# Gathers in threes, casts half a unit later, two units loaded instead of made

### What does this kernel compute?

```python
e = stack([tbl_f[ids[:, f]] for f in range(32)], axis=1)      # (2048, 32, 16)
x0 = xk = e
for W in (W0, W1, W2):                                        # (32, h, 64)
    xk = relu(einsum('bmd,bhd,mhk->bkd', x0, xk, W))
    outs.append(sum(xk, axis=2))
h = concatenate(outs + [dense_ctx], axis=1)                   # (2048, 208)
h = relu(h @ W_top1 + b_top1)                                 # 512
h = relu(h @ W_top2 + b_top2)                                 # 256
y = h @ W_top3
```

### Which lines change?

Units 18 and 22 leave the set of units that are made on chip, so their `kept` tiles are loaded (by ScalarE's DMA queue, six units ahead). The high cast of a block stands at (first - 3, 3) instead of (first - 3, 1), the middle cast at (first - 2, 1) instead of (first - 3, 3). The x1 step of the block before stands at (first - 3, 3) in both. GpSimd's gathers are regrouped: up to three at a time, all behind products of layer 1; its folds and splits stand between them in a new order.

```diff
-MADE_LATER = {2, 4, 6, 8, 10, 12, 14, 16, 18, 20, 22, 24, 28}
+MADE_LATER = {2, 4, 6, 8, 10, 12, 14, 16, 20, 24, 28}
@@ stages()
         if s >= TURNED:
-            put(first - 3, 1, "high", s)
-            put(first - 3, 3, "mid", s)
+            put(first - 3, 3, "high", s)
+            put(first - 2, 1, "mid", s)
@@ gpsimd
             gather(2, 3, 6)
-            after(1, 3, 2, 6, 8)
+            after(1, 2, 2, 6, 8)
+            after(1, 3, 3, 0, 2)
             split_turned(2)
-            after(1, 4, 3, 0, 2)
-            after(1, 5, 3, 2, 4)
-            after(2, 0, 3, 4, 5)
-            after(1, 6, 3, 5, 7)
-            after(2, 1, 3, 7, 8)
-            fold_z12(0)
+            after(1, 4, 3, 2, 5)
+            after(1, 5, 3, 5, 8)
+            after(1, 6, 4, 0, 2)
             split_turned(3)
-            after(1, 7, 4, 0, 2)
-            after(2, 2, 4, 2, 3)
-            after(1, 8, 4, 3, 5)
-            after(2, 3, 4, 5, 6)
-            after(1, 9, 4, 6, 8)
-            after(2, 4, 5, 0, 1)
+            fold_z12(0)
+            after(1, 7, 4, 2, 5)
+            after(1, 8, 4, 5, 8)
             fold_z12(1)
-            after(1, 10, 5, 1, 3)
+            after(1, 9, 5, 0, 3)
             split_rest(4)
-            after(2, 5, 5, 3, 4)
+            after(1, 10, 5, 3, 4)
             split_low(4)
             after(1, 11, 5, 4, 6)
             fold_z3(0)
             after(1, 12, 5, 6, 8)
-            after(1, 13, 6, 0, 2)
-            fold_z12(2)
-            after(2, 8, 6, 2, 3)
-            split_rest(5)
-            after(1, 14, 6, 3, 4)
-            split_low(5)
-            fold_z3(1)
-            after(1, 15, 6, 4, 5)
-            after(2, 10, 6, 5, 6)
-            after(1, 16, 6, 6, 7)
-            after(2, 11, 6, 7, 8)
-            after(1, 17, 7, 0, 1)
-            fold_z12(3)
-            after(2, 12, 7, 1, 2)
-            split_rest(6)
-            after(1, 18, 7, 2, 3)
-            split_low(6)
-            fold_z3(2)
-            after(1, 19, 7, 3, 5)
-            after(2, 14, 7, 5, 6)
-            after(1, 20, 7, 6, 8)
+            for s in (6, 7):
+                n = 4 * s - 11
+                after(1, n, s, 0, 2)
+                fold_z12(s - 4)
+                after(1, n + 1, s, 2, 4)
+                split_rest(s - 1)
+                gather(s, 4, 5)
+                split_low(s - 1)
+                after(1, n + 2, s, 5, 6)
+                fold_z3(s - 5)
+                after(1, n + 3, s, 6, 8)
             fold_z12(4)
```

More of the change, by code:

```diff
@@ L455, in _ @@
             gather(2, 3, 6)
-            after(1, 3, 2, 6, 8)
+            after(1, 2, 2, 6, 8)
+            after(1, 3, 3, 0, 2)
             split_turned(2)
-            after(1, 4, 3, 0, 2)
-            after(1, 5, 3, 2, 4)
-            after(2, 0, 3, 4, 5)
-            after(1, 6, 3, 5, 7)
-            after(2, 1, 3, 7, 8)
-            fold_z12(0)
-            split_turned(3)
-            after(1, 7, 4, 0, 2)
-            after(2, 2, 4, 2, 3)
-            after(1, 8, 4, 3, 5)
-            after(2, 3, 4, 5, 6)
-            after(1, 9, 4, 6, 8)
-            after(2, 4, 5, 0, 1)
+            after(1, 4, 3, 2, 5)
+            after(1, 5, 3, 5, 8)
+            after(1, 6, 4, 0, 2)
+            split_turned(3)
+            fold_z12(0)
+            after(1, 7, 4, 2, 5)
+            after(1, 8, 4, 5, 8)
             fold_z12(1)
-            after(1, 10, 5, 1, 3)
+            after(1, 9, 5, 0, 3)
             split_rest(4)
-            after(2, 5, 5, 3, 4)
+            after(1, 10, 5, 3, 4)
             split_low(4)
```

### Where does the old version spend its time?

The page is one execution under the profiler, slowest core; times in us unless marked ns, Lnnn a source line. Parts: engine busy times, 40 slices in busy tenths (PEclk is TensorE's granted clock), DMA queues, the critical chain, the costliest instruction groups (busy, mean ns, idle before and its releaser), DMA issues.

```text
span 226.3 us, 2838 instructions; the slowest of 8 cores (219.4 to 226.3 us)
## 1 busy us (share of the span) xinstructions
PE 181.3 (80%) x1050; PEld 83.7 (37%) x1050; DVE 158.6 (70%) x94; ACT 99.8 (44%) x198; POOL 103.3 (46%) x145
## 2 busy tenths in 40 slices
PE   0016646998894979769975999899769999999995
PEld 0003322552551534124322433334233435753674
DVE  0445359449939959496958499969368999975920
ACT  2002633764272374477346666673176533213212
POOL 4877134324674546488248446750241401300940
PEclk9999996799999799999996999999958999999999
DMA  4966956937228029089249746497296880000000
GB/s 95 289 145 107 208 81 123 220 50 164 33 25 181 4 17 221 6 189 192 23 127 267 177 63 160 83 207 142 58 229 126 183 184 3 0 0 0 3 0 0
DMA packets 15168, 24.80 MB, mean 110 GB/s; under 512 B 10274, under 2 KB 11572, under 8 KB 12724
## 3 DMA queue, kind: packets, MB, share of 16 engines
q10 hardware_dynamic: 2242, 14.70, 28.7%
q1 hardware_dynamic: 10866, 9.41, 19.4%
q0 software_dynamic: 2048, 0.53, 3.5%
HBM read 24.10 MB, written 0.53 MB: 109 GB/s over the span
## 4 chain that ended last, share of the span: by engine, by line
DMA 30%; PE 25%; POOL 19%; DVE 12%; issue 9%; ACT 2%; SPq 1%; DVEq 0%
DMA emb<-in_table,idx 17%; PE accs L895 15%; POOL emb L383 12%; DVE prod L761 11%; DMA back<-x_rows 7%; DMA x_rows<-emb 5%; PE accs L891 3%; POOL left L407 2%; PE quad L907 2%; POOL x L412 2%; SPq L340 1%; POOL x L420 1%; PE quad L827 1%; PE acc L855 1%; ACT x L518 1%
## 5 line engine op out<-in xcount | busy, mean ns | idle before, releaser
L895 PE MATMUL accs<-prod,w2s 128*64 128x512 f32 x224 | 113.8, 614 | 4.4 <-DVE prod L761 4.4
L895 PE MATMUL accs<-prod,w1s 128*64 128x512 f32 x224 | 113.7, 613 | 0.1
L761 DVE TENSOR_TENSOR prod<-kept,quad 128x2048 f32<-128x2048 f32 x31 | 70.9, 2292 | 16.8 <-ACT quad L550 12.9
L383 POOL DMA_INDIRECT emb<-in_table,idx x64 | 60.9, 951 | 39.5 <-DVE prod L761 14.4
L761 DVE TENSOR_TENSOR prod<-kept,xp 128x2048 f32<-128x2048 f32 x29 | 66.3, 2287 | 12.0 <-ACT xp L574 9.9
L827 PE MATMUL quad<-x,select 128*64 128x512 bf16 x186 | 43.3, 436 | 26.6 <-DVE x L716 12.2
L895 PEld LDWEIGHTS accs<-prod,w1s 128*64 128x64 f32 x224 | 31.3, 142 | 34.6 <-issue 27.1
L530 ACT ACTIVATE sq<-quad 128x512 f32<-128x512 f32 x40 | 23.7, 598 | 41.4 <-PE quad L827 41.2
L539 ACT COPY kept<-quad 128x512 f32<-128x512 f32 x52 | 29.7, 586 | 24.7 <-PE quad L827 24.4
L895 PEld LDWEIGHTS accs<-prod,w2s 128*64 128x64 f32 x224 | 31.3, 142 | 11.0 <-DVE prod L761 6.6
L827 PEld LDWEIGHTS quad<-x,select 128*64 128x64 bf16 x186 | 13.3, 119 | 58.2 <-issue 31.2
(11 more groups left out here) (65 smaller groups left out, 108.6 us busy)
## 6 DMA issues: line engine op xcount, KB each, us to landing
kept<-x_rows ACTq DMA_DIRECT2D x26, 512.0 KB, 6.6
kept<-x_rows SPq DMA_DIRECT2D x10, 512.0 KB, 8.4
top<-in_top ACTq DMA_DIRECT2D x1, 1026.0 KB, 6.9
emb<-in_table,idx POOLq DMA_INDIRECT x64, 4.3
back<-x_rows SPq DMA_DIRECT2D x12, 64.0 KB, 2.9
select<-in_select SPq DMA_DIRECT2D x1, 544.0 KB, 8.0
all_in<-in_w_all SPq DMA_DIRECT2D x1, 512.0 KB, 5.3
w1s<-in_w SPq DMA_DIRECT2D x1, 512.0 KB, 9.2
```

What stands on the lines that cost most here:

```text
L383: pool.indirect_dma_start(emb[:, s, j, :], None, table, bass.IndirectOffsetOnAxis(ap=idx[:, J * s + j:J * s + j + 1].bitcast(U32), axis=0) ...
L761: nc.vector.tensor_tensor(products_of(layer, q), kept[:, q % KEPT, :, :], x.unsqueeze(1).to_broadcast([128, GT, BLK]), ALU.mult).then_inc( ...
L895: last = mm(accs[64 * (layer - 1):64 * layer, s % 2, :], wk[layer][:, t, :], made, start=t == 0, stop=t == 15)
```

### How long did it take before?

| what | value |
|---|---|
| measured time, median of 3 | 230.87 us (230.07 to 231.81) |
| profiled execution | 228.07 us |
| its span, slowest core (3) | 226.3 us (cores 219.4 to 226.3) |
| PE / DVE / ACT / POOL busy | 181.3 / 158.6 / 99.8 / 103.3 us |
| DMA moved | 24.80 MB, mean 110 GB/s |
| granted clock of core 3 | 0.955 |

### What was expected?

The prediction took each block's ring from block 4 on as the bound, with TensorE limiting what it gives back. Terms summed to 15.5 us, less 1; a little under half, 6.5 us, was counted, giving 224.5 us (219.5 to 230.0).

### What happened to the run time?

Slower: a run takes 1.9% more time than it did.

The changed kernel takes 234.88 us (median of 4, 233.62 to 236.83) where the kernel before takes 230.47 us (229.79 to 231.81): ratio 1.0191, 95% interval 1.0099 to 1.0283. So it is slower, by between 1 and 3%. The profiled execution took 234.13 us; its slowest core (5) has a span of 232.3 us, where core 3 had 226.3 us before.

The account below looks back on a forecast made before the run.

Parts of the forecast that it names:

- The ring through gather, store, bring-back and casts: Blocks from 4 on: last gather, store, bring-back and casts release the next block's first product; the last 50 us are TensorE's.
- Earlier gathers: Gathers of blocks 2, 3 and 4 issued earlier, under waits: 2.2, about 2.7 and 2.5 us; block 6 gains about 1.
- the whole sum: All gains together: upper sum 15.5 us, less 1 for the low part, of which a little under half, 6.5 us, was counted.
- The move of the casts: Middle cast placed after the activation releasing the next block's first product: about 2.0 us less wait, low part about 1 later.
- The saved 2.0 us: Subtraction and middle cast, about 2.0 us, leave the wait before the next block's first product in each stalled block.
- the cost of about 1 us: Each low part waits for the activation, about 1 us later; the sum was lowered by 1 us for it.
- Two made units fewer: 16 selector matmuls (3.7 us) leave TensorE and 8 copies (4.7 us) leave ScalarE; two 512 KB loads are added.
- the windows for the limit: TensorE, full from 128 to 160 and from 168 us on, was said to limit what the ring can give back.
- The strongest way to the other side: Loads of units 18 and 22 meet gathers and stores, stretching each ring 2 to 3 us: 233 us; slower had chance 0.10.

### Why was the prediction wrong?

The prediction was 224.5 us (219.5 to 230.0) with 0.74 on faster; 234.88 us were measured. The main cause of the loss is that the change puts large loads beside the small transfers that carry the ring of each block (last gather, store of the rows, bring-back, casts), in two ways. A load is two DMAs of 512 KB, the transfers of the ring have 64 KB each. The loads of units 18 and 22, no longer made on chip, lengthen the store of a block's gathered rows: with the new gathers and the old cast places, block 5's store took 2.5 us without them and 5.8 us with them (median of the cores). The later high cast lets ScalarE issue the loads of units 19, 23 and 27 before the cast has its rows, and they lengthen the bring-back from about 3 us to between 4 and 8 us. With the new gather order alone the kernel took 220.68 us beside 228.86 (0.9643); with the added loads too 0.9918; with the later casts instead 0.9989; with both 1.0191. By these ratios the loads cost 2.9% (0.9918 / 0.9643), the casts 3.6%, and both 5.7%. That is less than the 6.5% that the two would make if they multiplied, but the difference is within the intervals of these ratios. Either part was measured with the new gather order only.

- *The ring through gather, store, bring-back and casts bounds the stretch up to block 7's low part; TensorE bounds what follows.* Right. Over the eight kernels that were profiled the time from the end of that low part to the end of the span stayed between 57.6 and 60.4 us on every core, while the moment at which it ends went from 156.3 (gathers alone, median of the cores) over 163.5 (before) to 170.3 us (the change).
- *Earlier gathers give 2.2 + 2.7 + 2.5 us, and about 1 us in block 6.* Right in all, and not cut to half as the whole sum was: the terms make 7.4 us, with block 6 8.4, and the gather order alone gave 8.2 us (228.86 - 220.68). It is not shown term by term: the first two make 4.9 us, and block 3's first product started 6.3 us earlier with the gather order alone (88.9 instead of 95.2 us, medians of the cores).
- *The move of the casts costs nothing but about 1 us at the low part, and takes subtraction and middle cast, about 2.0 us, out of the wait in each stalled block.* This step failed: the loads that the move releases were put at nothing. It looked at what stands between high cast and x1 on ScalarE and not at what stands behind the high cast. In the kernel before, the wait for the returning rows was also a gate: the load of a block's last unit (19, 23 or 27) stood behind it. On core 3 the high cast began at 136.90 us and the load was issued at 136.96; after, on core 5, the load went out at 132.25 and the cast began at 141.47. The diff does not touch the line that places this load. When only these three loads were put behind the high cast again, the changed kernel went from 1.0191 to 0.9959, and the bring-backs went from about 6 to 2.9 us.
- *The saved 2.0 us themselves.* Not seen. With the added loads in both kernels, the first product of block 3 started at 88.5 us with the old and with the later casts by the median of the cores, and by their mean at 88.9 and 88.2 us. With the units made on chip and the three loads held back, the later casts gave 0.9764, beside 0.9643 for the old places. By the chain and the program order, which no run changes by themselves, the ring runs on through the low part, which releases TensorE's sums and stands before GpSimd's next gathers. From the start of the subtraction to the end of the low part of block 7 it took 3.0 us before and 3.9 us in every kernel that has the later casts: the cost of about 1 us had been forecast, but was charged only once though each ring pays it, and the gain that it was set against was not on the path.
- *Two made units fewer free 3.7 us of TensorE and 4.7 us of ScalarE.* The work did go (16 matmuls, 8 copies), but nothing of it was left in the time: with the gather order alone, adding the two loads in its place took the ratio from 0.9643 to 0.9918, and TensorE's wait for low parts from 1.8 to 10.3 us (mean of the cores; 18.9 us in the full change). The step took a full engine in the windows for the limit (full from 128 to 160 us of the kernel before, but for 136 to 144, where it was busy 7.18 of 8 us); it is full only as long as the ring delivers. The price on the other side was mis-sized as well: two 512 KB loads were counted, and four DMAs of 512 KB came (26.90 MB moved instead of 24.80).
- *The strongest way to the other side: the new loads stretch each ring by 2 to 3 us, 233 us.* That was the right mechanism for one half of the loss, and its size was roughly met in one block of three: with the gather order in both, the added loads made block 5's store 3.3 us longer and block 7's 0.9 us. Block 6's was already 4.6 us with the gather order alone (2.2 to 2.7 us on four cores, 6.6 to 8.0 us on four) and went to 4.9 us. The other half, the loads released by the later cast, is not in it, so that its 233 us lies near the measured 234.88 us is in part luck. Its weight of 0.10 was too low, since the trace of the kernel before already showed a store of 4.61 us and a gather landing of 5.58 us in busy stretches, against 2.2 us for a store in quiet ones.

The Trainium skill, "DMA: Bandwidth & Descriptors", section "Issuing engines are not separate DMA queues", says that DMAs started by the scalar, sync or gpsimd engine run on the same 16 DMA engines and interleave. The traces agree: with the load of unit 18 on ScalarE's queue issued ahead of block 5's 64 KB store on SyncE's queue, the store took 5.1 us, and with that load moved behind the high cast 2.2 us (medians of the cores; the other three loads stood behind the high cast in both kernels).

The granted clock was lower after the change (0.86 to 0.91 on the eight cores in 90 to 165 us, against 0.93 to 0.98). On core 5 it fell to 0.50 behind TensorE's idle time at 136 to 144 us, so there it followed the wait. The time behind the last low part did not grow. What the lower clock cost ahead of it was not measured apart; the mean time of a contraction matmul over the whole span, 613 to 614 ns before and 620 ns after, makes that 3 us of matmul time in sum over 448 matmuls. So it may have a share in the loss, but it does not lengthen a wait that ends with a landing, and these are the waits that grew.

### What carries over to other kernels?

When a wait moves in an in-order engine's program, list every DMA issue that stood behind it: the wait may be what kept large loads away from small transfers on the critical ring. Before work is traded for bytes, look at what the DMA engines carry just then, and count the DMAs and bytes that the trade adds; an engine that is full in the windows isn't the limit if a ring of transfers feeds it. A change of several parts is to be run part by part: here one part gained 3.6% and the other two together lost more than that.

### What did the runs show of the hardware that was not expected?

A 64 KB store took 2.2 us where the DMA engines were 0.37 busy, and 6.4 us where they were 0.94 busy with 512 KB loads in flight. In medians of the cores over all kernels the store took 2.2 to 2.7 us or 4.3 to 6.4 us, and the three-copy bring-back about 3 us or 4 to 8 us. Moving loads off the store moved the delay to the next transfer: with all five loads (units 18, 19, 22, 23, 27) held until the high cast, one store was back at 2.2 us, but the landing of the last gather rose to 9.1 to 9.5 us on all cores, 9.53 us on core 5, where it was 4.42 us in the change, and the kernel was slower (1.0057) than with the three loads held (0.9959).
